# Decoder layer with eight experts on one core: another order of the last cross-attention stage, no GpSimd wait for stored rows, earlier W1 halves, earlier tile loads

## The diff under test

- GpSimd no longer waits for its own landed rows; VectorE waits, where it overwrites the rows, for `rows_stored` itself. One page of the first fill of x2_rows is now stored by GpSimd.
- The halves of W1 of experts 6 and 7 are made by VectorE in the first batch, not by ScalarE and GpSimd in the last stage.
- In the last cross stage the page bookkeeping comes ahead of the attention output, the eight low halves of W2 are spread differently over VectorE's order (the first one after `columns(1)`, seven ahead of the tile loop and not five), scores and softmax transposes go query tile by query tile, and `variance(0)` comes after `probs_T(1)`. Three of ScalarE's W2 halves wait for the second variance of the norm.
- TensorE does the first transposes and up products of the tile loop before it waits for W2's halves, for the list of experts and for b2.
- A tile's buffer is fetched anew once the variance of the tile before is computed (`o_var`), and not once its normalised rows are written (`o_ready`).

```diff
             sp.wait_ge(cleared, 2)
-            sp.dma_start(x2_rows.rearrange("(t p) c -> p t c", p=P),
-                         xr[:, 0:1, :].to_broadcast([P, SORTED, ROW])).then_inc(filled, 16)
+            sp.dma_start(x2_rows[0:(SORTED - 1) * P].rearrange("(t p) c -> p t c", p=P),
+                         xr[:, 0:1, :].to_broadcast([P, SORTED - 1, ROW])).then_inc(filled, 16)
             with sp.Fori(0, ROUNDS - 1) as i:
...
                 if not (isinstance(i, int) and i * XG + c < XG):
-                    sp.wait_ge(o_ready, i * XG + c + 1 - XG)
+                    sp.wait_ge(o_var, i * XG + c + 1 - XG)
                 row = sp.value_load(row_of[0:1, part(i * XG + c, 1)], min_val=0, max_val=(SORTED - 1) * P)
...
             sp.wait_ge(ordered, 1)
-            sp.wait_ge(rows_stored, 16 * TT * ROUNDS)
+            sp.wait_ge(rows_stored, 16 * TT * ROUNDS + 16)
             for c in range(EARLY):
...
             sp.dma_start(b2_halves[0:2].rearrange("r (e n) -> r e n", e=E).bitcast(F32), bias_rows[:, :, HID:BIAS]).then_inc(b2_back, 16)
-            sp.wait_ge(rows_stored, 16 * TILES)
+            sp.wait_ge(rows_stored, 16 * TILES + 16)
             for c in range(EARLY, XG):
...
                 nc.gpsimd.memset(kept_before[:], 0.0).then_inc(route_consts, 1)
-            nc.gpsimd.memset(unused[:], 0.0).then_inc(rows_sent, 1)
             pool.wait_ge(route_consts, 12)
...
             nc.gpsimd.memset(token, NOWHERE).then_inc(cleared, 1)
+            pool.wait_ge(cleared, 2)
+            nc.gpsimd.dma_start(x2_rows[(SORTED - 1) * P:SORTED * P], xr[:, 0, :]).then_inc(rows_stored, 16)
             nc.gpsimd.memset(seg[:], 1.0).then_inc(route_consts, 1)
...
 
-            def rows_free(b):
-
-                landed = fixed(pool, waited, (b + 1) * (16 * TT))
-                pool.wait_ge(batch_consts, 3)
-                pool.wait_ge(rows_stored, landed)
-                nc.gpsimd.memset(unused[:], 0.0).then_inc(rows_sent, 1)
-
             with pool.Fori(0, ROUNDS) as i:
...
                 sorted_rows(i)
-                rows_free(i)
 
             power(2 * ROUNDS)
-            for e in range(2 * ROUNDS, E):
-                low_half(0, e)
             power(2 * ROUNDS + 1)
...
 
-            for e in range(2 * ROUNDS, E):
-                high_half(0, e)
             def high_half_2(e):
...
                 high_half_2(e)
+            act.wait_ge(var_ready, 4 * ROUNDS + 2)
+            for e in range(3, 6):
+                high_half_2(e)
             softmax(ROUNDS)
-            for e in range(3, E):
+            for e in range(6, E):
                 high_half_2(e)
...
             to_rows(w_o, yT)
-            keep_clock(12)
+            pe.wait_ge(full_ready, 1)
+            full_before()
+            keep_clock(8)
             half_done = keys(ROUNDS, 0)
...
             last_key = keys(ROUNDS, 1)
-            pe.wait_ge(full_ready, 1)
-            full_before()
             keep_clock(3)
-            exps = cross_scores(last_key, [2, 3])
+            exps = cross_scores(last_key, [2]) + 1
             done = probs_T(exps, 0)
-            keep_clock(5)
+            cross_scores(last_key, [3])
             cross_out(0, done)
...
             done = probs_T(exps, 1)
-            keep_clock(8)
+            keep_clock(5)
             cross_out(1, done)
...
             tile_T(0, 2)
-            pe.wait_ge(experts_known, 1)
-            list_by(av_bank, 0, page_e[:, 0:1]).then_inc(listed, 1)
             pe.wait_ge(g_empty, g.value(g.at))
+            hidden_T(0, 0)
+            tile_T(0, 3)
+            up(0, 2, known, (3,))
             pe.wait_ge(b2_back, 16)
             pe.wait_ge(w2_halved, E)
-
-            step(0, 0, known, (3,))
+            down(0, 0, known)
+            pe.wait_ge(experts_known, 1)
+            list_by(av_bank, 0, page_e[:, 0:1]).then_inc(listed, 1)
+            hidden_T(0, 1)
+            tile_T(0, 4)
+            up(0, 3, known, (4,))
             pe.wait_ge(routed, 1)
-            step(0, 1, known, (4,))
+            down(0, 1, known)
...
 
-            def cross_out(n):
+            def cross_out(n, more=True):
...
                 dve.wait_ge(g_empty, g.value(g.at))
-                variance(n)
+                if more:
+                    variance(n)
...
 
-            def order_pages():
+            def count_before():
...
                 dve.wait_ge(g_empty, g.value(g.at))
+
+            def order_pages():
+
                 own(nc.vector.tensor_tensor(place[:, 3:4], page_col[:, 2:3], place[:, 1:2], ALU.subtract))
...
             heads_T(2)
+            dve.wait_ge(w1_loaded, 16)
+            for e in range(2 * ROUNDS, E):
+                halved((w1_hi[:, e], w1_lo[:, e]), w1_lo[:, e].bitcast(F32)).then_inc(w1_halved, 1)
             attend(0, 3)
...
                 attend(i + 1, 0)
-                dve.wait_ge(rows_sent, i + 1)
+                dve.wait_ge(rows_stored, i * (16 * TT) + 16)
                 rows(i, 0)
...
             heads_T(GROUPS - 1)
+            own(nc.vector.tensor_tensor(two_rows[:], ident[:, 0:1], ident[:, 1:2], ALU.add))
+            nc.vector.tensor_scalar(ones_r, ones[:], two_rows[:, 0:1], None, ALU.mult).then_inc(ones_ready, 1)
             copied(yT, [0, 1])
+            bookkeeping()
+            full_pages()
             dve.wait_ge(res_loaded, ROUNDS * 16 + 16)
...
             attn_out(1)
+            count_before()
             normalised(x1, 2 * ROUNDS, 0, x1_ready)
...
             normalised(x1, 2 * ROUNDS, 1, x1_ready)
-            low_halves([0])
-            cross_scores(range(2))
-            columns(1)
-            bookkeeping()
-            full_pages()
-            own(nc.vector.tensor_tensor(two_rows[:], ident[:, 0:1], ident[:, 1:2], ALU.add))
-            nc.vector.tensor_scalar(ones_r, ones[:], two_rows[:, 0:1], None, ALU.mult).then_inc(ones_ready, 1)
-            low_halves([1])
-            cross_scores(range(2, TT))
+            cross_scores([0])
             order_pages()
+            cross_scores([1])
+            columns(1)
+            low_halves([0])
+            cross_scores([2])
             probs_T(0)
-            cross_out(0)
+            low_halves([1])
+            cross_scores([3])
+            cross_out(0, more=False)
             first_lists()
             probs_T(1)
-            dve.wait_ge(rows_sent, ROUNDS + 1)
+            variance(0)
+            low_halves([2])
+            dve.wait_ge(rows_stored, ROUNDS * (16 * TT) + 16)
             rows(ROUNDS, 0)
-            low_halves([2, 3])
+            low_halves([3])
             cross_out(1)
             columns(0)
+            low_halves([4])
             rows(ROUNDS, 1)
...
             tile_T(0, 1)
-            low_halves([4])
+            low_halves([5])
             logits(ROUNDS)
+            low_halves([6])
             gates(ROUNDS)
             slots(ROUNDS)
-
             bookkeeping(more=False)
...
 
+            low_halves([7])
             tile_T(0, 2)
+            step(0, 0)
             last_list()
-            low_halves(range(5, E))
-            for c in range(4):
+            for c in range(1, 4):
                 step(0, c)
```

More of the change, by code:

```diff
@@ L148, in decoder_layer @@
         plan = sb("plan", [P, 6, E])
-        unused = sb("unused", [P, 1])
         raw = at[:, 3 * STRIPS - 2:, :].rearrange("p a l -> p (a l)")
@@ L227, in decoder_layer @@
         var_ready, rstd_ready = sems("var_ready rstd_ready")
-        gate_diff, gate_exp, rows_stored, rows_sent = sems("gate_diff gate_exp rows_stored rows_sent")
+        gate_diff, gate_exp, rows_stored = sems("gate_diff gate_exp rows_stored")
         hot_ready, ranked, slot_ready, routed, cleared, filled = sems("hot_ready ranked slot_ready routed cleared filled")
@@ L1057, in _ @@
             tile_T(0, 2)
+            pe.wait_ge(g_empty, g.value(g.at))
+            hidden_T(0, 0)
+            tile_T(0, 3)
+            up(0, 2, known, (3,))
+            pe.wait_ge(b2_back, 16)
+            pe.wait_ge(w2_halved, E)
+            down(0, 0, known)
             pe.wait_ge(experts_known, 1)
             list_by(av_bank, 0, page_e[:, 0:1]).then_inc(listed, 1)
-            pe.wait_ge(g_empty, g.value(g.at))
-            pe.wait_ge(b2_back, 16)
-            pe.wait_ge(w2_halved, E)
-            step(0, 0, known, (3,))
+            hidden_T(0, 1)
+            tile_T(0, 4)
+            up(0, 3, known, (4,))
             pe.wait_ge(routed, 1)
-            step(0, 1, known, (4,))
+            down(0, 1, known)
             next_experts = [pe.alloc_register(f"expert_{n}") for n in range(3)]
@@ L1461, in _ @@
             normalised(x1, 2 * ROUNDS, 1, x1_ready)
+            cross_scores([0])
+            order_pages()
+            cross_scores([1])
+            columns(1)
             low_halves([0])
-            cross_scores(range(2))
-            columns(1)
-            bookkeeping()
-            full_pages()
-            own(nc.vector.tensor_tensor(two_rows[:], ident[:, 0:1], ident[:, 1:2], ALU.add))
```

(16 more changed lines are left out.)

## What the kernel has to compute

```python
x = layernorm(x + linear_attention(x, Wq, Wk, Wv, Wo))          # weights (q.k)^2, causal, 16 heads of 16
score = (x @ WQ) @ (ctx @ WK).T / sqrt(256)                     # causal mask
x = layernorm(x + softmax(score) @ (ctx @ WV))
gates = softmax((x @ w_red) @ (wg / max(norm(wg), 1e-4)).T)     # 2048 tokens x 8 experts
idx, s = argmax(gates), max(gates)
o = (gelu(x @ W1[idx] + b1[idx]) @ W2[idx] + b2[idx]) * s       # W1 (8, 256, 512), W2 (8, 512, 256)
x = layernorm(x + o)
```

## Where the time went without the edit

| | before |
|---|---|
| time, median of 3 runs | 414.19 us (412.36 to 416.35) |
| profiled execution: its time | 414.16 us |
| profiled execution: span | 412.4 us |
| busy share of the span | TensorE 86%, VectorE 61%, ScalarE 36%, GpSimd 32% |
| mean granted clock of TensorE | 0.953 of full speed |
| last cross stage, 262 to 296 us: TensorE busy, VectorE busy, granted clock | 26.48 us, 26.13 us, 0.85 |
| stretch before the first down product, 296 to 305 us: the same | 4.33 us, 6.69 us, 0.69 |
| feed-forward loop, 319.5 to 408 us: the same | 74.91 us, 53.12 us, 0.98 |

### One profiled run, no edit

How to read it: one execution, slowest core, us unless ns; L and a number is a source line. 1 busy time by engine, 2 the same in 40 slices (tenths; PEclk the granted TensorE clock), 3 DMA queues, 4 the chain that set the end, 5 groups by cost and what they waited for, 6 DMA issues and landing times.

```text
span 412.4 us, 8179 instructions
## 1 busy us (share of the span) xinstructions
PE 356.7 (86%) x2681; PEld 270.1 (65%) x2682; DVE 253.0 (61%) x733; ACT 147.5 (36%) x179; POOL 132.3 (32%) x192
## 2 busy tenths in 40 slices
PE   6979969999979999979999987579859999999970
PEld 6754638765757765758765766558748888878870
DVE  3572326785477795477794474858755655656661
ACT  2335512345441335541445552014213233333320
POOL 2062210203264213264213273500062343343442
PEclk9999979999999999999999999669869999999996
DMA  8988001110003110001100029101011121121100
GB/s 267 336 287 256 2 1 52 51 52 2 1 2 102 51 51 0 0 0 64 38 0 0 0 69 347 45 0 47 23 51 42 53 62 62 51 69 53 29 21 1
DMA packets 23017, 27.22 MB, mean 66 GB/s; under 512 B 1936, under 2 KB 19883, under 8 KB 22996
## 3 DMA queue, kind: packets, MB, share of 16 engines
q1 hardware_dynamic: 21124, 22.73, 17.5%
q0 software_dynamic: 1872, 4.22, 2.8%
HBM read 19.64 MB, written 8.22 MB: 68 GB/s over the span
## 4 chain that ended last, share of the span: by engine, by line
PE 54%; DVE 19%; issue 8%; DMA 6%; ACT 6%; POOL 4%; SPq 1%; DVEq 0%; POOLq 0%; ACTq 0%
PE bank L671 10%; PE s_banks L743 10%; PE bank L758 8%; PE s_banks L870 5%; DMA at_space<-x_rows 4%; PE bank L813 4%; PE bank L893 4%; ACT at_space L522 3%; PE s_banks L788 2%; DVE at_space L1243 2%; PE bank L826 2%; DMA x_rows<-xr,slot_i 2%; DVE mx L1219 2%; PE bank L767 2%; PE bank L663 1%
## 5 line engine op out<-in xcount | busy, mean ns | idle before, releaser
L522 ACT ACTIVATE at_space<-s_banks 128x2048 f32<-128x2048 f32 x40 | 75.2, 1879 | 93.9 <-PE s_banks L743 93.9
L383 POOL TENSOR_SCALAR_AFFINE_SELECT at_space<-at_space 128x512 f32<-128x512 f32 (+1 forms) x56 | 38.5, 702 | 121.5 <-ACT at_space L522 121.5
L743 PE MATMUL s_banks<-work 32*128 32x128 f32 (+3 forms) x512 | 45.8, 460 | 0.9 <-ACT at_space L522 0.4
L758 PE MATMUL bank<-at_space,work 128*32 128x128 f32 (+3 forms) x512 | 38.9, 446 | 6.6 <-POOL at_space L383 6.5
L489 POOL DMA_INDIRECT out<-tok,put x23 | 23.9, 1037 | 56.0 <-DVE tok L1522 54.8
L758 PEld LDWEIGHTS bank<-at_space,work 128*32 128x32 f32 x512 | 15.3, 111 | 32.2 <-issue 17.8
L743 PEld LDWEIGHTS s_banks<-work 32*128 32x128 f32 x512 | 22.3, 183 | 13.1 <-issue 5.9
L589 ACT ACTIVATE tok<-s_banks 128x512 f32<-128x512 f32 x23 | 13.8, 599 | 38.9 <-PE s_banks L875 38.9
L1161 DVE COPY batch_space<-bank 128x512 f32<-128x512 f32 x16 | 11.1, 692 | 25.9 <-PE bank L758 25.9
L394 POOL TENSOR_TENSOR rstd<-ve,half 128x2 f32<-128x2 f32 x16 | 11.4, 716 | 46.4 <-DVE ve L1183 46.3
L445 POOL DMA_INDIRECT x_rows<-xr,slot_i x16 | 18.9, 1183 | 14.0 <-DVE slot_i L1298 9.8
(11 more groups left out here) (240 smaller groups left out, 840.9 us busy)
## 6 DMA issues: line engine op xcount, KB each, us to landing
work<-in_x SPq DMA_DIRECT2D x8, 512.0 KB, 3.6
w_lo<-in_L_ffn_W SPq DMA_DIRECT2D x1, 4096.0 KB, 17.4
at_space<-in_L_ffn_W SPq DMA_DIRECT2D x4, 1024.0 KB, 11.7
x_rows<-xr SPq DMA_DIRECT2D x1, 2967.0 KB, 13.4
at_space<-x_rows SPq DMA_DIRECT2D x23, 129.0 KB, 2.0
work<-in_ctx SPq DMA_DIRECT2D x4, 512.0 KB, 3.3
out<-tok,put POOLq DMA_INDIRECT x23, 2.6
at_space<-in_L_attn_Wq SPq DMA_DIRECT2D x1, 256.0 KB, 2.8
```

Of the source, the lines that this page charges most:

```text
L383: ins = nc.gpsimd.affine_select(out=diag, in_=diag, compare_op=ALU.is_ge, fill=zero, base=0, pattern=[[0, diag.shape[1]], [1, P]], channel ...
L522: nc.scalar.activation(at[:, unit % 5 * STRIPS:(unit % 5 + 1) * STRIPS, :], s_space[:], ACT.Square, scale=float(F) ** -0.5).then_inc(s_tak ...
L743: last = nc.tensor.matmul(s_bank[a][:, col:col + L - j * P], k_all[rows, chunk, j * P:(j + 1) * P], q_of[parity][rows, chunk, j * P:L], st ...
L758: last = nc.tensor.matmul(av_bank[32 * a:32 * a + 32, j * P:L], v_ext[:, j, head_of(hg, a), :], at[:, unit * STRIPS + a, col:col + L - j * ...
```

## Expected

A serial VectorE, TensorE and GpSimd chain paces the last cross stage; nearly full TensorE, often waiting for pages, the tile loop. 414.2 - 11.8 + 2.5 - 6 + 0.5 = 399.4 us, 8 times in 10 between 394.5 and 406.5.

## Timing with the edit

New time over old: 0.9544, so faster.

| | before | after |
|---|---|---|
| time, median | 414.81 us (412.36 to 416.35, 4 runs) | 395.77 us (393.95 to 397.33, 4 runs) |
| ratio, 95% interval | | 0.9544 [0.9504, 0.9584] |
| span of the profiled execution | 412.4 us | 393.2 us |
| TensorE, VectorE busy | 86%, 61% | 88%, 65% |
| mean granted clock | 0.953 | 0.972 |

The change takes 19.0 us away; 14.8 us were predicted. Four points that both traces have split the span (one profiled execution of each kernel): VectorE's copy of the two halves of yT (the start of the last stage), TensorE's transposes of tile 5, and TensorE's last hidden transposes.

The account below looks back on a forecast made before the run.

Parts of the forecast that it names:

- The loop of tiles: Loop over 23 expert tiles: fetches start at the variance, so the 6.4 us of page waits nearly all go; 6 us gained.
- The norm's pow, held back on GpSimd until the rows had landed: Last cross stage: VectorE idles 3.83 us for the pow while the batch's rows land; without that wait 3.8 us gained.
- The first low half of W2 ahead of the scores: Last cross stage: expert 0's low half, 2.28 us beside GpSimd's work, leaves the front of the scores; about 2 us gained.
- W1's halves in the first batch: First batch: 4.7 us of VectorE work barely fits before a copy that waits 5.39 us for TensorE; 0.5 us lost.
- The full pages and W2's last halves: Last cross stage: TensorE's waits of 4.7 us for pages and 4.4 us for W2; 3 us gained from each.
- What was given back: Last stage: a low half ahead of the slots, and tile 5 waiting for the last rows, take back about 2.5 us.
- The way to a slower kernel: First batch's W1 work outgrows its gap, reordered low halves bound the last stage; near 419 us; slower by over 1%: 0.02.

## Review

### Why the prediction was right, and where its sizes were off

**The outcome and its main cause.** 395.77 us against 414.81 us, where 399.4 us was forecast with a range from 394.5 to 406.5 us: inside it, near the lower end. The largest single cause is the earlier fetch of the tiles' pages: alone in the kernel before, this one line took the time from 414.95 us to 404.37 us, and putting it back in the kernel after gave 404.6 us. Second is the last cross stage, 12.1 us shorter up to tile 5. There the two small parts, no wait on GpSimd for the stored rows and W1's last halves made in the first batch, gave 6.9 us without the new order (with the early fetch that kernel took 400.74 us), and the new order 5.2 us. Ahead of the last stage the kernel after was 1.2 us later, of which 1.0 us is traced to the first batch. The prediction had both places and all signs right, and 4.2 us too little in size, mostly in the tile loop (2.7 us) and in the last stage (2.8 us net), against 0.7 us too little cost ahead of it. The two largest errors have the same sign, so they did not cancel.

**The loop of tiles: right mechanism, term too small.** The prediction was 6 us, from the 6.4 us that TensorE's waits for a page add up to. The measured stretch from tile 5 to the last hidden transposes went from 81.7 us to 73.0 us, 8.7 us, both in the kernel after and with the one line alone. The list of waits is short of the loss because a wait counts only from the modelled end of the last matmul. In a full loop the next matmul starts before that end (0.12 us behind the one before, which is drawn 0.28 us long), and the transposes behind a gap take 0.44 us and not 0.38 us. The distance between the same instruction of two neighbouring tiles shows all: 3.89 us and then 4.99 or 4.73 us before, 3.84 us after, so 1.2 and 0.9 us lost in two tiles where the list has 1.0 and 0.7 us. The list for the weight loads had 8.7 us, in ten waits, which would have been the better term. The floor of 3.84 us per tile was also there to be read before, in every second tile.

**The norm's pow, held back on GpSimd until the rows had landed: right.** 3.8 us were counted. Without the wait VectorE's first normalisation came 7.3 us behind the start of the stage and not 11.2 us, and 3.6 us of that still stood at tile 5 with this part alone. That kernel took 412.62 us, 2.3 us less (ratio 0.9934, interval 0.9895 to 0.9972); its profiled execution, at 415.82 us a long one, had the full gain in the stage, but was 2.2 us late at its start and lost 3.0 us in the tile loop, which was still with the late fetch. There a page came 2.19 us late, and TensorE went on at a granted clock of 0.72 for 6 us. The start of the stage varied from 246.3 to 249.8 us over all eight profiles, and what makes that up is open beyond the 1.0 us told below. Why the late fetch cost 81.7, 84.7, 83.0 and 80.6 us in the loops of four kernels, where the early one gave 73.0 or 72.9 us in each of four, is open as a whole.

**The first low half of W2 ahead of the scores: right, and shared with W1.** About 2 us were counted for moving it, as it ran at 2.28 us beside GpSimd's work on W1. With only W1's halves moved to the first batch, the low half went from 2.28 to 1.22 us and the normalisation beside it from 1.97 to 0.73 us. Of these 2.3 us 1.1 us were left at tile 5. Together with the missing wait on GpSimd the two parts gave 6.9 us in the stage, more than their 3.6 and 1.1 us alone. Part of that is shown: without the wait alone the second normalisation met GpSimd's halving and took 2.75 us, so with W1 gone too it and the low half together save 3.1 us and not 2.3 us. Why only 1.1 us of the 2.3 us stayed when the wait was still there is open.

**W1's halves in the first batch: the fit was right, the price missed.** The prediction compared the 4.7 us of work with VectorE's gap of 5.39 us ahead of a copy, and counted 0.5 us lost. The work fitted: it took 4.6 us, and VectorE was still idle for 2.37 us before that copy. What the prediction did not see is GpSimd beside it, whose two masks ahead of the last attention sums went from 1.22 us to 2.20 or 2.21 us in all five kernels that had the move, so TensorE started those sums 1.0 us later. The slowdown goes both ways: 1.22 to 2.20 us for two masks on GpSimd beside VectorE's work, and 1.22 to 2.28 us for a subtraction on VectorE beside GpSimd's. The Trainium skill (SBUF — State Buffer, section "SBUF: two separate sides") says that VectorE and GpSimd have one port pair in common, an exclusive lock: a GpSimd operation, and a VectorE operation in a two-port mode or with two SBUF inputs (against a GpSimd one that reads SBUF), each hold it for the whole instruction, and the other waits. The traces agree in the direction, with these numbers; that one operation stood still until the other ended was not looked at. By the time alone the move is neither gain nor loss (415.73 us against 414.95 us, interval 0.9984 to 1.006).

**The full pages and W2's last halves: right in place, too small in size.** These are the two waits of TensorE that the new order removes, 4.7 us for the full pages and 4.4 us for the last halves of W2. 3 us were counted for each, less 2.5 us given back by later slots and tile 5, so 3.5 us. With the early fetch and the two small parts but without the new order both waits, 4.4 us and 3.9 us, were still there. With it the stretch was 5.2 us shorter still. The terms left out that TensorE works slowly behind such a gap. With the old order it got a granted clock of 0.64 in the 7 us of scores behind the first gap and 0.50, that is 1.2 GHz, in the 5 us behind the second; with the new order 1.00, 2.4 GHz, in both places. The eight matmuls of the scores of query tiles 2 and 3 took 5.21 us in the first case, and 1.56 and 1.88 us in the second. But the new order has a slow stretch of its own: TensorE waits 2.73 us for the last normalised rows and then runs at 0.52 from 282 to 289 us, where its gate product takes 3.35 us and not 1.95 us. Over the whole stretch the mean granted clock was 0.82 before, 0.89 with those three, and 0.91 with the new order too. So how much of the 1.7 us beyond the count is the clock's was not separated; that wait, and the clock behind it, are what the new order still leaves to gain.

**What was given back: in place for tile 5, not measured for the rest.** 2.5 us were counted for the low half ahead of the slots and for tile 5. TensorE waited 2.19 us for the page of tile 5, once. What the low half costs by itself no run shows. The wait for tile 5 is also why the new entry of the tile loop is worth nothing: with the old entry put back the kernel took 394.4 us, the wait for W2's halves was 1.1 us, and that for tile 5 1.6 us. So the new order of the last stage alone took 2.8 of the 3.9 us of that wait away; one low half of W2 (1.22 us), and not three (3.47 us), is left behind the slots.

**The way to a slower kernel did not come.** The prediction named one, near 419 us: W1's work outgrows its gap, and the last stage is bound by the reordered low halves. The work fitted, and the low halves did not hold the slots back: the slots were ready 42.8 us behind the start of the stage, not 51.8 us, with two more low halves ahead of them.

### What to carry to other kernels

In a software-pipelined loop look at the distance between the same instruction of neighbouring turns: if it alternates, a buffer comes free too late, and the difference to the shortest distance without a wait is the loss, which the sum of listed waits understated here (6.4 us for 8.7 us). A buffer may be refilled once its last reader is done; here the signal of a later step cost 7.6 to 8.7 us in the loop over 23 tiles. A gap in TensorE costs its own length and can cost a slower clock behind it, and a wait that is taken out may come back elsewhere with its slow stretch, so read the granted clock of the whole stage after the change. Work moved between VectorE and GpSimd must be looked at on both of them, in the stage it leaves and in the one it enters.

### What the runs showed of the hardware

- Two masks of GpSimd (128x512) took 1.22 us beside an idle VectorE and 2.20 us beside casts and a subtraction of 128x1024 on VectorE; VectorE's second subtraction took 1.23 us, the one that ran beside the masks 1.60 us.
- A normalisation of two 128x256 instructions on VectorE took 0.73 us with GpSimd idle, and 1.97 and 2.75 us beside GpSimd's subtractions of 128x512.
- Four indirect row stores took 6.76 us to land after the last was issued while 1 MB loads of W2 ran (before, 250.41 us), and 2.98 us for the last batch, when no other transfer ran (after, 296.87 us).
- TensorE's granted clock was 0.51 in the 4 us behind a gap in which it was busy for 0.61 us of 5 us (before, 300 to 309 us), and 1.00 in the 4 us behind one of 1.01 us of 3 us (after, 291 to 298 us). Behind a gap of 2.73 us it fell from 1.00 to 0.66 in 281 to 285 us and 0.50 in 285 to 289 us (after).
